# Feed-forward of a fused attention and feed-forward layer: lag of eight tiles, one second-half output tile summed beside the first half, second weight loaded in four parts

### What is the reference?

```python
# x: 16 x 2048 x 1024
x = x + attention(layernorm(x))          # one head, over channels; not touched by the change
h = layernorm(x)                         # per row
h = float2fix(h @ w1 + b1)               # 1024 -> 4096, rounded to multiples of 1/256
h = pwlin_gelu(h)                        # linear between 33 points of GELU on [-4, 4], rounded
out = float2fix(h @ w2 + b2)             # 4096 -> 1024, rounded
x = x + out
```

### Which lines change?

`LAG` goes from 5 to 8: in every chunk the second product runs eight hidden tiles behind the first. The output tile of the right half for the first 128 rows is summed beside the left half, one matmul for each hidden tile (`second_half_0`, bank 6, its own semaphore); the other three of the right half keep groups of four. `ffn1` uses banks 4 to 7 for the first eight tiles only, then 4 and 5. The output tiles are written in a new order (`OUT_ORDER`) at new steps (`OUT_STEPS`). The last chunk's remaining products are put in another order, and two of its right-half tiles use banks 4 and 5. The second weight lies in four pieces of memory instead of two, and three of its sixteen loads are issued before the end of the attention part.

```diff
@@ -20,7 +20,9 @@
 D = 1024
 FF = 4096
 NF = 32
-LAG = 5
+LAG = 8
+OUT_ORDER = [4, 0, 1, 2, 3, 5, 6, 7]
+OUT_STEPS = {7: 0, 8: 1, 9: 2, 10: 3, 11: 4, 14: 5, 20: 6, 28: 7}
 N_TOKENS = [[24], [25, 26], [27], [28, 29], [30], [31], [], [], []]
 NX = 4
 SCALE = float(np.float32(1.0) / np.float32(np.sqrt(np.float32(2048.0))))
@@ -73,7 +75,11 @@
 
 
 def h_bank(n):
-    return 4 + (n % 4 if n < 32 else n % 2)
+    return 4 + (n % 4 if n < 8 else n % 2)
+
+
+def half1_bank(c, tt):
+    return 2 + tt if c == 7 and tt >= 2 else 6 + tt % 2
 
 
 def build_program():
@@ -144,7 +150,8 @@
         mrow = [sb(f"mrow{i}", [128, 1024], F32, off)
                 for i, off in enumerate((OFF_N + 8192, OFF_ROWS, OFF_NW, OFF_N + 8192))]
         w1 = sb("w1", [128, 32, 1024], BF16, OFF_Z)
-        w2 = [sb(f"w2{'ab'[h]}", [128, 32, 512], BF16, OFF_P + 32768 * h) for h in range(2)]
+        w2_off = [[OFF_P, OFF_WV], [OFF_GW, OFF_TM]]
+        w2 = [[sb(f"w2{'ab'[h]}{i}", [128, 16, 512], BF16, w2_off[h][i]) for i in range(2)] for h in range(2)]
         yt = sb("yt", [128, 8, 4, 4, 128], BF16, OFF_ZT)
         z2cm = [sb("z2cmA", [128, 8, 512], BF16, OFF_NW), sb("z2cmB", [128, 8, 512], BF16, OFF_RING)]
         ub = sb("ub", [128, 512], I32, OFF_RING + 8192)
...
@@ -358,7 +366,8 @@
             def load_half(n):
                 if n >= NX:
                     s.wait_ge(d_out[n % NX], 16 * (n // NX))
-                s.dma_start(out=xh[n % NX][:], in_=half_tile(x1scr, n // 8, n % 8)).then_inc(d_xh[n % NX], 16)
+                s.dma_start(out=xh[n % NX][:],
+                            in_=half_tile(x1scr, n // 8, OUT_ORDER[n % 8])).then_inc(d_xh[n % NX], 16)
 
             load_z2cm(1)
             for n in range(NX - 1):
@@ -371,7 +380,7 @@
                 if n + NX - 1 < 64:
                     load_half(n + NX - 1)
                 s.wait_ge(S["v_o"], n + 1)
-                s.dma_start(out=half_tile(ys, c, k), in_=xh[n % NX][:]).then_inc(d_out[n % NX], 16)
+                s.dma_start(out=half_tile(ys, c, OUT_ORDER[k]), in_=xh[n % NX][:]).then_inc(d_out[n % NX], 16)
             for i in range(NX):
                 s.wait_ge(d_out[i], 16 * len(range(i, 64, NX)))
 
@@ -646,15 +655,13 @@
                 o = 512 * (j % 2) + 128 * (ft % 4)
                 return slice(o, o + 128)
 
-            HALF1_BANKS = [6, 7]
-
             def y_tile(c, ft, tt):
                 q, r = ft // 8, ft % 8
                 return yt[:, r, q, tt, :] if c % 2 == 0 else yt[:, r, tt, q, :]
 
             def ffn1(c, ft):
                 n = 32 * c + ft
-                if n >= 34:
+                if n >= 10:
                     t.wait_ge(S["a_k"], n - 1)
                 elif n >= 4:
                     t.wait_ge(S["a_k"], n - 3)
@@ -671,27 +678,39 @@
                     t.wait_ge(d_w2a[ft // 4], 16)
                 for tt in range(4):
                     if ft == 0 and c >= 1:
-                        t.wait_ge(S["v_u"], 8 * (c - 1) + tt + 1)
+                        t.wait_ge(S["v_u"], 8 * (c - 1) + tt + 2)
                     elif ft == 0 and tt == 0:
                         t.wait_ge(S["v_x1"], 32)
-                    mm = t.matmul(bank(tt), y_tile(c, ft, tt), w2[0][:, ft, :], start=(ft == 0), stop=(ft == 31))
+                    mm = t.matmul(bank(tt), y_tile(c, ft, tt), w2[0][ft // 16][:, ft % 16, :],
+                                  start=(ft == 0), stop=(ft == 31))
                     if ft == 31:
                         mm.then_inc(S["pe_o"], 1)
 
+            def second_half_0(c, ft):
+                if c == 0 and ft % 4 == 0:
+                    t.wait_ge(d_w2b[ft // 4], 16)
+                if ft == 0 and c >= 1:
+                    t.wait_ge(S["v_u"], 8 * (c - 1) + 7)
+                elif ft == 0:
+                    t.wait_ge(S["a_k"], 7)
+                t.matmul(bank(half1_bank(c, 0)), y_tile(c, ft, 0), w2[1][ft // 16][:, ft % 16, :],
+                         start=(ft == 0), stop=(ft == 31)).then_inc(S["pe_p"], 1)
+
             def second_half(c, tt, r):
                 if r == 0:
-                    if tt >= 2:
-                        t.wait_ge(S["v_u"], 8 * c + 4 + tt - 1)
-                    elif c >= 1:
-                        t.wait_ge(S["v_u"], 8 * (c - 1) + 4 + tt + 3)
+                    if tt == 1 and c >= 1:
+                        t.wait_ge(S["v_u"], 8 * c)
+                    elif tt == 1:
+                        t.wait_ge(S["a_k"], 8)
+                    elif c == 7:
+                        t.wait_ge(S["a_k"], 253 + tt)
                     else:
-                        t.wait_ge(S["a_k"], 31 + tt)
-                if c == 0 and tt == 0 and r == 0:
-                    t.wait_ge(S["d_w2b"], 128)
-                if tt == 0:
+                        t.wait_ge(S["v_u"], 8 * c + (1 if tt == 2 else 6))
+                if tt == 1:
                     t.wait_ge(S["a_i"], 32 * c + 24 + r + 1)
                 for q in range(4):
-                    mm = t.matmul(bank(HALF1_BANKS[tt % 2]), y_tile(c, 8 * q + r, tt), w2[1][:, 8 * q + r, :],
+                    mm = t.matmul(bank(half1_bank(c, tt)), y_tile(c, 8 * q + r, tt),
+                                  w2[1][q // 2][:, 8 * (q % 2) + r, :],
                                   start=(r == 0 and q == 0), stop=(r == 7 and q == 3))
                 mm.then_inc(S["pe_y"], 1)
 
@@ -700,33 +719,40 @@
                 for ft in range(32):
                     ffn1(c, ft)
                     if c == 0:
-                        if 24 <= ft < 27:
-                            first_half(0, 2 * ft - 32)
-                            first_half(0, 2 * ft - 31)
-                        elif ft >= 8:
-                            first_half(0, ft - 8 if ft < 24 else ft - LAG)
-                    elif ft < LAG:
-                        second_half(c - 1, 0, ft)
-                        first_half(c - 1, 32 - LAG + ft)
-                    elif ft < 10:
-                        for grp in (2 * ft - LAG, 2 * ft - LAG + 1):
-                            second_half(c - 1, grp // 8, grp % 8)
-                    elif ft < 15:
-                        first_half(c, 2 * ft - 20)
-                        first_half(c, 2 * ft - 19)
+                        if ft >= LAG:
+                            first_half(0, ft - LAG)
+                            second_half_0(0, ft - LAG)
+                        continue
+                    if ft < 8:
+                        first_half(c - 1, 24 + ft)
+                        second_half_0(c - 1, 24 + ft)
+                        if ft >= 3:
+                            second_half(c - 1, 1, ft - 3)
+                    elif ft < 13:
+                        for grp in (2 * ft - 11, 2 * ft - 10):
+                            second_half(c - 1, 1 + grp // 8, grp % 8)
+                    elif ft < 18:
+                        first_half(c, 2 * ft - 26)
+                        first_half(c, 2 * ft - 25)
                     else:
-                        second_half(c - 1, ft // 8, ft % 8)
                         first_half(c, ft - LAG)
-            for tt in range(2):
+                        if ft < 27:
+                            grp = ft - 3
+                            second_half(c - 1, 1 + grp // 8, grp % 8)
+                        else:
+                            for k in range(5 * (ft - 27), min(5 * (ft - 26), 24)):
+                                second_half_0(c, k)
+            for ft in range(24, 28):
+                first_half(7, ft)
+                second_half_0(7, ft)
+            for tt in range(1, 4):
                 for r in range(4):
                     second_half(7, tt, r)
-                for ft in ((27, 28), (29, 30, 31))[tt]:
-                    first_half(7, ft)
-            for tt in range(2):
+            for ft in range(28, 32):
+                first_half(7, ft)
+                second_half_0(7, ft)
+            for tt in range(1, 4):
                 for r in range(4, 8):
-                    second_half(7, tt, r)
-            for tt in range(2, 4):
-                for r in range(8):
                     second_half(7, tt, r)
 
 
@@ -1030,26 +1056,27 @@
                                        op0=ALU.mult, op1=ALU.add).then_inc(S["v_h"], 1)
 
             def out_half(n):
-                c, h, tt = n // 8, (n % 8) // 4, n % 4
+                c, h, tt = n // 8, OUT_ORDER[n % 8] // 4, OUT_ORDER[n % 8] % 4
                 if h == 0:
                     v.wait_ge(S["pe_o"], 4 * c + tt + 1)
-                elif c == 7 and tt < 2:
-                    v.wait_ge(S["pe_y"], 32 * c + 12 + 4 * tt)
+                elif tt == 0:
+                    v.wait_ge(S["pe_p"], 32 * (c + 1))
+                elif c == 7:
+                    v.wait_ge(S["pe_y"], 24 * c + 12 + 4 * tt)
                 else:
-                    v.wait_ge(S["pe_y"], 32 * c + 8 * (tt + 1))
+                    v.wait_ge(S["pe_y"], 24 * c + 8 * tt)
                 if n == 0:
                     v.wait_ge(S["g_b2"], 1)
```

(36 more changed lines are left out.)

### What did one profiled run look like?

How to read it: one execution, slowest core, us unless ns; L and a number is a source line. 1 busy time by engine, 2 the same in 40 slices (tenths; PEclk the granted TensorE clock), 3 DMA queues, 4 the chain that set the end, 5 groups by cost and what they waited for, 6 DMA issues and landing times.

```text
span 1333.2 us, 21959 instructions; the slowest of 8 cores (1329.9 to 1333.2 us)
## 1 busy us (share of the span) xinstructions
PE 1309.6 (98%) x6238; PEld 597.1 (45%) x6238; DVE 1030.9 (77%) x1687; ACT 814.7 (61%) x1303; POOL 574.8 (43%) x413
## 2 busy tenths in 40 slices
PE   6999999999999998999999999999999999999998
PEld 3444454444444443444444444444444444444443
DVE  7466745733258898988998898898889889889884
ACT  5326634615157887676666666667667666666760
POOL 5624677548047201444444434344444444443440
PEclk9999999999999999999999999999999999999999
DMA  8996569699979893200310220130031022002003
GB/s 276 172 230 177 162 194 264 243 235 233 195 181 319 170 174 72 75 33 17 80 59 22 50 78 17 34 102 25 17 87 57 17 56 72 17 32 79 18 17 111
DMA packets 85131, 148.87 MB, mean 112 GB/s; under 512 B 40684, under 2 KB 40716, under 8 KB 85012
## 3 DMA queue, kind: packets, MB, share of 16 engines
q1 hardware_dynamic: 78100, 122.30, 31.2%
q0 software_dynamic: 6912, 25.17, 11.5%
HBM read 122.25 MB, written 41.96 MB: 123 GB/s over the span
## 4 chain that ended last, share of the span: by engine, by line
PE 86%; DVE 6%; issue 4%; ACT 2%; DMA 2%; DVEq 0%; SPq 0%; ACTq 0%; POOL 0%; POOLq 0%
PE pf L664 29%; PE pf L694 17%; PE pf L677 15%; PE pf L553 5%; PE pf L383 4%; PE pf L419 4%; PE pf L537 3%; PE pf L497 3%; PE pf L445 2%; DVE gb L1016 1%; DVE mx L836 1%; PE pf L518 1%; DVE rbits L1029 1%; DVE bn L903 1%; DMA x1scr<-xo 1%
## 5 line engine op out<-in xcount | busy, mean ns | idle before, releaser
L1429 POOL TENSOR_TENSOR gb<-gb,ga 128x512 f32<-128x512 f32 x224 | 321.4, 1435 | 477.7 <-ACT gb L1209 477.7
L1029 DVE SCALAR_TENSOR_TENSOR rbits<-ga,gb 128x512 int32<-128x512 f32 x256 | 285.5, 1115 | 0.4
L1199 ACT ACTIVATE kb<-pf,b1x 128x512 int32<-128x512 f32 x256 | 174.8, 683 | 167.8 <-PE pf L664 167.0
L677 PE MATMUL pf<-w2a,yt 128*128 128x512 bf16 x1024 | 258.1, 381 | 6.4 <-ACT yt L1217 3.4
L694 PE MATMUL pf<-w2b,yt 128*128 128x512 bf16 x1024 | 252.5, 379 | 0.1
L664 PE MATMUL pf<-z2cmA,w 128*128 128x512 bf16 x1024 | 241.9, 381 | 0.0
L664 PE MATMUL pf<-z2cmB,w 128*128 128x512 bf16 x1024 | 241.9, 379 | 0.0
L1024 DVE SCALAR_TENSOR_TENSOR gb<-rbits,gb 128x512 f32<-128x512 int32 x256 | 230.5, 900 | 0.1
L1208 ACT ACTIVATE ga<-kb 128x512 f32<-128x512 int32 x256 | 160.0, 625 | 90.7 <-DVE rbits L1029 89.7
L1209 ACT ACTIVATE gb<-kb,c 128x512 f32<-128x512 int32 x256 | 181.5, 709 | 0.0
L1006 DVE TENSOR_SCALAR rbits<-kb 128x512 int32<-128x512 int32 x256 | 111.9, 437 | 81.2 <-ACT kb L1199 79.6
(11 more groups left out here) (108 smaller groups left out, 1097.3 us busy)
## 6 DMA issues: line engine op xcount, KB each, us to landing
ring<-xs SPq DMA_DIRECT2D x48, 512.0 KB, 6.7
ring<-xt_h SPq DMA_DIRECT2D x32, 512.0 KB, 12.5
x1scr<-xo SPq DMA_DIRECT2D x32, 512.0 KB, 5.4
xh<-x1scr SPq DMA_DIRECT2D x64, 256.0 KB, 2.6
ys<-xh SPq DMA_DIRECT2D x64, 256.0 KB, 2.0
z2scr<-z2b SPq DMA_DIRECT2D x32, 256.0 KB, 3.7
w<-w_h POOLq DMA_DIRECT2D x16, 512.0 KB, 14.1
xin<-xs SPq DMA_DIRECT2D x15, 512.0 KB, 13.5
```

The source lines that it names most:

```text
L677: mm = t.matmul(bank(tt), y_tile(c, ft, tt), w2[0][:, ft, :], start=(ft == 0), stop=(ft == 31))
L1029: v.scalar_tensor_tensor(out=rbits[n % 5][:], in0=ga[n % 3][:], scalar=256.0, in1=gb[n % 3][:], op0=ALU.mult, op1=ALU.add).then_inc(S["v_h ...
L1199: a.activation(out=kb[n % 3][:], in_=bank(h_bank(n)), func=AF.Identity, bias=b1x[:, n % 32:n % 32 + 1], scale=256.0).then_inc(S["a_k"], 1)
L1429: g_.tensor_tensor(out=gb[n % 3][:], in0=gb[n % 3][:], in1=ga[n % 3][:], op=ALU.subtract).then_inc(S["g_d"], 1)
```

### How fast was the old version?

| | |
|---|---|
| time, three executions | 1336.63, 1337.46, 1379.1 us (median 1337.46) |
| profiled execution | 1334.79 us, span 1333.2 us |
| TensorE matmul busy | 1309.6 us, 98% of the span |
| VectorE busy | 1030.9 us, 77% |
| ScalarE busy | 814.7 us, 61% |
| GpSimd busy | 574.8 us, 43% |
| chain that ended last, TensorE's share | 86% |
| lines of the feed-forward in that chain | `ffn1` 29%, `second_half` 17%, `first_half` 15% |

### Did it help?

The kernel now needs 0.95% more time.

| | before | after |
|---|---|---|
| median time | 1336.62 us (6 runs) | 1350.26 us (6 runs), undisturbed ones 1347.95 us |
| profiled execution | 1334.79 us, span 1333.2 us | 1347.07 us, span 1345.5 us |
| ratio of times | | 1.0095, 95% interval 1.0083 to 1.0107 |

A forecast was written before the change was run, and what follows sets the result against it. TensorE was taken as the bound from the feed-forward's start (4096 matmuls at 0.216 us, 884 us). Terms +2.5 - 6 + 3.5 + 6.4 gave about +6 us, to 1343 us; it said 1342, range 1334 to 1348 us.

The forecast's parts named there:

- TensorE's waits for the fourth left-half PSUM bank: In the seven later chunks, the bank is free 22 us after step 7, requested after 21.5: 0.5 us a chunk, 3.5 us lost.
- the end: Behind the last matmul, five late output tiles and sync-queue rounds of 3.65 us: end 10.5 us behind, not 4; 6.4 us lost.
- The head: First chunk's start: the weight wait goes, ScalarE's copies out of PSUM stand last instead; 2 to 3 us lost.
- the wait for the weight: At the head, TensorE's 2.95 us wait for the second weight's first piece goes, since three pieces come early.
- the wait of 3.08 us near the end of the chunk: First chunk: this wait for an activation after three doubled steps goes, with slow matmuls and small followers; 6 us won.

### Why was the prediction wrong?

The prediction had the direction and the mechanisms, and too small a size. Its terms add up to 6.4 us, which from 1337.46 us is 1343.9 us; it said 1342 us, 4.5 us more than before (range 1334 to 1348), without a reason for the difference. The kernel took 1350.26 us, with 12.7 us of slowdown by the ratio.

**The step that failed.** It is the term for TensorE's waits for the fourth left-half PSUM bank (the part of the accumulator memory in which that output tile is summed): 0.5 us a chunk, 3.5 us in all. Measured were 0.95 us a chunk, 6.7 us in all. That is 3.2 us of the 4.5 us by which the core in the middle came out above the sum (10.9 against 6.4 us); the end adds 0.8 us and the first chunk 0.7 us, less 0.2 us ahead of the feed-forward. A further 1 to 2 us is the distance of the slowest core, which the sum did not have.

**The main cause.** Two places lose 6.7 and 7.2 us; 3.0 us are won ahead of them. From the second chunk on, TensorE waits once a chunk, seven times, for the fourth left-half PSUM bank, because VectorE writes five output tiles in five consecutive steps (a step is the work on one hidden tile) of 4.41 us. With one group of four matmuls (0.86 us) moved ahead of that request, the seven waits were gone and the kernel took 5.8 us less. At the end, five output tiles become ready only 10.4 us before the last matmul, and the sync queue, which waits for a store before the next load, turns one round in 3.7 to 4.0 us. With the residual tiles loaded ahead, the kernel took 5.3 us less. With both edits it was level with the one before (ratio 1.0005, 0.9993 to 1.0018). These runs had plain loads in place of the transposing ones, which changed the kernel before by nothing that could be measured; the changed kernel without either edit had a ratio of 1.0071 with them, and 1.0095 with the transposing loads.

**The bank waits: mechanism right, size wrong.** The prediction put the fourth bank free some 22 us after step 7 and the request at 21.5 us, 0.5 us a chunk. Counted from the end of that step's first-layer matmuls (548.80 us), the request came at 21.6 us and the bank was free at 22.5: the release was nearly 0.5 us later than estimated, and the restart took another 0.14 us. The stretch from the second chunk to the last matmul grew by 6.7 us; the moved group took 6.1 us of it back, and where the other 0.6 or 0.7 us lie is open. A difference of two numbers near 22 us was given to half a microsecond, and its error was as large as itself. In each of these steps one VectorE operation takes 1.5 to 1.76 us instead of 0.41 to 0.68, while GpSimd subtracts. The Trainium skill, "SBUF — State Buffer", section "SBUF: two separate sides", says that a VectorE operation with two SBUF inputs and a GpSimd operation that reads SBUF lock a shared port pair against each other, one blocked for the other's whole instruction. The trace agrees for the scalar_tensor_tensor of line 1050, which has two such inputs (1.76 us where GpSimd's operation began first, 0.68 us otherwise). The operation of 1.5 us has one input, and the trace does not show whether the rule covers it. No run here took GpSimd's work away, so this cause of the long steps is not shown.

**The end: mechanism right, a little small.** Forecast was an end 10.5 us behind the last matmul, 6.4 us lost; it came 11.3 us behind, 7.2 us lost. The term was the turnaround: 3.65 us was read from one pair of loads, and under five tiles in a row it was 3.7 to 4.0 us. Most of it is the landing of a store that was issued 0.4 us behind a load: 3.3 to 3.5 us. A store that went out alone landed after 2.0 us, and so did all eight once the residual tiles were loaded ahead (2.0 to 2.1 us). The Trainium skill, "DMA: Bandwidth & Descriptors", section "Anatomy of one DMA — SWDGE (gpsimd) path", says that a transfer has a fixed cost of about 2 us, mostly the confirmation that the last byte has landed. The page measured it for GpSimd's queue; here, on the sync queue, the 2.0 us of a store of 256 KB hold the moving of its data too, so the fixed part is smaller than that, and behind a load the figure falls short (1331.92 us to the next load at 1335.24 us is 3.3 us).

**The head: right in kind.** It forecast that ScalarE's copies would take the place of the wait for the weight, 2 to 3 us lost, and that the wait of 3.08 us near the end of the chunk would go, 6 us won: 3.5 us won in all. The copies do stand there (1.81 and 1.05 us on the slowest core, the second up to 2.3 us on others), and the net gain by the median of the cores was 2.8 us. With the three early loads put back, waits of 3.0 and 1.6 us for the weight returned on core 0, and the ratio was 1.0100 instead of 1.0071.

**What the sum left out.** The prediction summed one core. In the changed kernel's executions the slowest core was 2.8 to 7.0 us above the median core; with plain loads in place of the transposing ones it was 1.1 to 2.6 us, and in the kernel before, with its transposing loads, 0.8 to 4.3 us (median 1.9). In the profiled one, two cores began the feed-forward 3 to 4 us late, after waits of 1.9 and 3.4 us in the attention's output stage. Ahead of it, on the slowest core, the early weight loads, issued at 355.8 to 361.2 us, meet the transposing loads, which hold the sync queue from 331.6 to 384.5 us. That this delays the two cores would fit, but no run took the early loads away and kept the transposing ones, so it stays open. By the medians of these distances (3.3 us against 1.3 and 1.9) I estimate it at 1 to 2 us of the time.

### What carries over to other kernels?

When output tiles are bunched, compare the moment their last PSUM bank is free with the moment TensorE asks for it, to a tenth of a microsecond, and keep a margin: here a lag of 1 us came back in every chunk, and moving one small group of independent matmuls ahead of the request paid it off. Before the order of the last products is changed, count what becomes ready together, and multiply it by the slowest engine or queue behind: here five tiles and 3.7 to 4.0 us. In that place a queue that waits for its own store before the next load should have its loads done beforehand.

### What did the runs show of the hardware?

- Replacing 64 transposing loads by plain ones of the same bytes changed the time of the kernel before by nothing that could be measured (0.9996, 0.9986 to 1.0006), although issuing eight of them had held the sync queue for 53.8 us in the first chunk, and eight plain ones 5.6 us. The second weight's first piece still arrived at about 453 us.
- A store of 256 KB on the sync queue landed 2.0 us after its issue when it went out alone, and 3.3 to 3.5 us after it when a load of 256 KB had gone out 0.4 us before. Stores 1.66 us apart, without loads, kept 2.0 to 2.1 us.
- The kernel before took 1336.1 us on one chip and 1346.6 us on another. Of the changed kernel with the group moved ahead there is a trace from each chip (on the second with the residual tiles loaded ahead too): the stretch from the second chunk to the last matmul was equal to 0.1 us (804.15 us), while the stretch up to the feed-forward (438.9 against 434.2 us) and the first chunk (90.4 against 86.5 us) were longer on the second chip.
